# A transformer block on one core: who subtracts the low half of the second tile of exponentials

## The diff under test

In every unit, not only in odd ones, GpSimd subtracts the second tile (the columns from T on), and VectorE the first. TensorE waits for GpSimd's count in every unit, ahead of the last of its four matmuls. The subtraction of the even units' second tile thus moves from VectorE's row, which had 1024 elements a partition, to a row of its own on GpSimd.

```diff
@@ GpSimd, for each unit @@
-                if unit % 2:
-                    h = unit // 2
-                    pool.wait_ge(ehi_done, b * UN + unit + 1)
-                    pool.tensor_tensor(e_lo[:, 1, T:], e_f[:, 1, T:], f32(e_hi[:, 1, T:]), ALU.subtract
-                                       ).then_inc(elo_pool, 1)
+                pool.wait_ge(ehi_done, b * UN + unit + 1)
+                pool.tensor_tensor(e_lo[:, unit % 2, T:], e_f[:, unit % 2, T:], f32(e_hi[:, unit % 2, T:]), ALU.subtract
+                                   ).then_inc(elo_pool, 1)
@@ VectorE @@
         def low_half(n, parity):
 
             dve.wait_ge(ehi_done, n + 1)
-            cols = slice(0, T if parity else 2 * T)
-            dve.tensor_tensor(e_lo[:, parity, cols], e_f[:, parity, cols], f32(e_hi[:, parity, cols]),
+            dve.tensor_tensor(e_lo[:, parity, 0:T], e_f[:, parity, 0:T], f32(e_hi[:, parity, 0:T]),
                               ALU.subtract).then_inc(elo_done, 1)
@@ TensorE, product @@
-                    if part == 1 and kk == 1 and pair == 1:
-                        pe.wait_ge(elo_pool, b * H + h + 1)
+                    if part == 1 and kk == 1:
+                        pe.wait_ge(elo_pool, b * UN + unit + 1)
```

## The program it belongs to

```python
def reference(x, c, ...):
    m0, m1, m2, m3, m4, m5 = split(silu(c) @ ada_w + ada_b, 6)
    y = layer_norm(x) * (1 + m1) + m0
    q, k, v = split(y @ qkv_w + qkv_b, 3)              # 16 heads
    attn = softmax(q @ k.T / sqrt(36)) @ v
    x = x + m2 * (attn @ out_w + out_b)
    y = layer_norm(x) * (1 + m4) + m3
    x = x + m5 * (gelu(y @ w1 + b1) @ w2 + b2)
    return x
```

## The kernel as it stood

| | |
|---|---|
| median of three runs | 2202.51 us |
| profiled execution, its own time | 2200.64 us |
| its span in the trace | 2198.8 us |
| busy over the span: TensorE / VectorE / ScalarE / GpSimd | 2077.9 / 1124.2 / 1030.9 / 434.6 us |
| attention stretch, 136 to 1204 us (1068 us): TensorE / VectorE / ScalarE / GpSimd | 1009.95 / 833.84 / 742.54 / 354.14 us |
| share of VectorE in the chain that ended last, whole span | 7% |
| granted TensorE clock, mean of the profiled execution | 0.984 |

### One profiled run, no edit

One profiled execution on the slowest core, in us unless ns is written; L12 is line 12 of the kernel. 1 busy time (PEld: TensorE's weight loads), 2 busy tenths in 40 slices (PEclk: granted clock), 3 DMA queues, 4 the chain that ended last, 5 costly groups with the idle time before them and its releaser, 6 DMA issues.

```text
span 2198.8 us, 29587 instructions
## 1 busy us (share of the span) xinstructions
PE 2077.9 (95%) x11676; PEld 1722.5 (78%) x11676; DVE 1124.2 (51%) x1955; ACT 1030.9 (47%) x1329; POOL 434.6 (20%) x411
## 2 busy tenths in 40 slices
PE   5888999999999999999986899999999999999998
PEld 2556778787787877878763898889889888988897
DVE  3377777778778777787787232221131212222212
ACT  2147576766767667676676223132222323232311
POOL 0012233333333332323235110101001010101010
PEclk8999999999999999999998899999999999999999
DMA  8523333343333443334461501002020202020100
GB/s 245 171 84 110 120 105 116 111 130 125 116 120 96 133 139 112 108 101 123 135 192 38 173 1 48 29 17 60 1 76 1 76 1 76 1 76 1 42 13 22
DMA packets 118127, 189.20 MB, mean 86 GB/s; under 512 B 33450, under 2 KB 33450, under 8 KB 117468
## 3 DMA queue, kind: packets, MB, share of 16 engines
q1 hardware_dynamic: 117092, 181.40, 26.4%
q10 hardware_dynamic: 896, 5.90, 0.8%
HBM read 129.99 MB, written 56.74 MB: 85 GB/s over the span
## 4 chain that ended last, share of the span: by engine, by line
PE 77%; DVE 7%; ACT 3%; issue 3%; POOL 1%; DMA 1%; SPq 0%; ACTq 0%; POOLq 0%
PE mm L1421 29%; PE pv L1729 9%; PE pv L1579 7%; PE sct L1732 6%; PE scs L1732 6%; PE mm L1450 4%; PE mm L1482 4%; PE scs L1492 4%; PE sct L1629 4%; DVE rowneg L1105 2%; DVE e_lo L1262 1%; PE mm L452 1%; PE pv L1589 1%; ACT e_hi L987 1%; DMA ks<-qk_scr 1%
## 5 line engine op out<-in xcount | busy, mean ns | idle before, releaser
L1347 DVE TENSOR_TENSOR h_lo<-g_f,h_hi 128x512 fp32r<-128x512 f32 x144 | 105.1, 730 | 690.0 <-ACT h_hi L1046 690.0
L1105 DVE TENSOR_REDUCE rowneg<-scs 128x1 f32<-128x512 f32 x512 | 345.9, 682 | 200.0 <-PE scs L1492 199.8
L1043 ACT ACTIVATE g_f<-mm,b_sb 128x512 f32<-128x512 f32 x144 | 99.1, 688 | 671.4 <-PE mm L1421 671.4
L979 ACT ACTIVATE e_f<-sct 128x1024 f32<-128x1024 f32 x256 | 260.4, 1017 | 122.9 <-PE sct L1629 119.9
L782 POOL TENSOR_TENSOR e_lo<-e_f,e_hi 128x512 fp32r<-128x512 f32 x128 | 169.4, 1323 | 693.3 <-ACT e_hi L987 693.2
L1421 PE MATMUL mm<-z_hi,w_hi 128*128 128x512 f32 x720 | 285.2, 396 | 2.5 <-DVE z_lo L1255 2.0
L1421 PE MATMUL mm<-z_lo,w_hi 128*128 128x512 f32 x720 | 284.3, 395 | 0.0
L1729 PE MATMUL pv<-w_piece,h_hi 128*128 128x256 f32 x1024 | 279.0, 281 | 0.5 <-DVE h_lo L1347 0.5
L987 ACT ACTIVATE e_hi<-e_f 128x1024 fp32r<-128x1024 f32 x256 | 270.9, 1058 | 7.2
L1262 DVE TENSOR_TENSOR e_lo<-e_f,e_hi 128x1024 fp32r<-128x1024 f32 (+1 forms) x256 | 259.4, 1013 | 8.0 <-ACT e_hi L987 7.7
L1492 PE MATMUL scs<-ks,qs 108*128 108x512 f32 x512 | 222.2, 438 | 22.9 <-DVE rowneg L1105 16.5
(11 more groups left out here) (173 smaller groups left out, 4225.2 us busy)
## 6 DMA issues: line engine op xcount, KB each, us to landing
qk_scr<-dense SPq DMA_DIRECT2D x72, 512.0 KB, 3.1
qs<-qk_scr SPq DMA_DIRECT2D x192, 144.0 KB
ks<-qk_scr SPq DMA_DIRECT2D x192, 144.0 KB
xt<-in_x SPq DMA_DIRECT2D x36, 288.0 KB, 4.1
xn<-x SPq DMA_DIRECT2D x32, 288.0 KB, 6.7
xr<-x SPq DMA_DIRECT2D x32, 288.0 KB, 5.8
out_x<-xr SPq DMA_DIRECT2D x32, 288.0 KB, 2.1
res<-in_x SPq DMA_DIRECT2D x28, 288.0 KB, 6.4
```

The source lines that it names most:

```text
L979: act.activation(e_f[:, unit % 2, :].rearrange("p (k t) -> p k t", k=2), sct[:, :, :], ACT.Exp, scale=SCALE).then_inc(sct_free, 1)
L1105: dve.tensor_reduce(rowneg[:, t, q * HQ + i:q * HQ + i + 1], scs[:, tile % 2, :], AX_X, ALU.max, negate=True).then_inc(scs_free, 1)
L1347: dve.tensor_tensor(h_lo[:, j % 2, :], g_f[:, j % 2, :], f32(h_hi[:, j % 2, :]), ALU.subtract).then_inc(s["h_done"], 1)
```

## Timing with the edit

Slower: a run takes 0.87% more time than it did.

The change makes the kernel slower: 2220.45 us (median of 4 runs, 2215.57 to 2227.55) against 2202.43 us before (four runs), a ratio of 1.0087 with a 95% interval of 1.0056 to 1.0118. The profiled execution of after took 2215.57 us.

A forecast was written before the change was run, and what follows sets the result against it. TensorE was taken to bound the attention stretch, so only its waits for VectorE could be won: 12 us, less 2.5 us for waits on GpSimd, about 10 us gained, giving 2192.5 us, range 2184 to 2201.

The forecast's parts named there:

- TensorE bounds the stretch, and only its waits for VectorE can be won.: Attention, 136 to 1204 us: TensorE busy 1009.95 of 1068 us; its waits for VectorE total 34.1 us in 43 waits.
- VectorE's subtraction falls from 1230 to 796 ns.: In 128 even units, 1024 to 512 elements a partition: 434 ns less each, 55.6 us of VectorE's work.
- Of 43 waits shortened by 434 ns, two thirds are won, 12 us.: TensorE's waits for VectorE: shortening all would save 18.7 us; shorter waits and queues without even units reduce it to 12.
- The waits for the turned attention: TensorE's waits for VectorE's turned attention, 9.3 us, counted in the 34.1 us that the change could shorten.
- 796 ns is more than half of 1230, so I already count what running beside GpSimd seems to cost.: VectorE's halved subtraction in even units: its 796 ns was taken to include the cost of running beside GpSimd.
- TensorE's wait for GpSimd's part, now in every unit, costs some 2 us more.: Second condition in every unit: 2.5 us of waits in 128 units before, as much again, taking the gain to about 10.
- The way to the other side that the forecast named: Even units: GpSimd's subtraction delayed, TensorE stops 1641 ns twice a batch; 26 us lost against 12 won, 2217 us; slower: 0.10.

## Afterwards

### Why the prediction was wrong

It forecast 2192.5 us, faster, and the kernel takes 2220.45 us, slower by 0.87% (0.56 to 1.18%).

The main cause is the collision of GpSimd's new subtraction in unit 30 (the last even one of the 32 units of a batch) with the two normalisations that VectorE makes there for the batch after next. The pair went from 1.05 to 2.01 us at each of six turns between batches. The row maxima queued behind it came later, TensorE's wait for them went from 1.07 to 2.02 us, and TensorE's clock then fell at five of the six turns. In the profiled execution the turns cost 11.1 of the 16.4 us by which attention ended later. At the price of the one turn without a fall, 0.6 us, the six stalls are some 3.5 us of that (an estimate); the rest came where the clock fell. With only unit 30's subtraction divided between the engines, 8 of 128, the kernel took 2210.96 us, 1.0048 times before; with GpSimd held there until the normalisations had ended, 2206.48 us, 1.0009 times (0.9998 to 1.0019). In the whole change the same wait of GpSimd's takes the ratio from 1.0087 to 1.0030.

Step by step:

- *TensorE bounds the stretch, and only its waits for VectorE can be won.* This holds for what was won: the wait for VectorE's low halves of the exponentials fell from 14.1 to 7.5 us. The wait for its row maxima rose, from 10.7 to 17.1 us.
- *VectorE's subtraction falls from 1230 to 796 ns.* It fell to 782 ns.
- *Of 43 waits shortened by 434 ns, two thirds are won, 12 us.* Too large: with GpSimd's new subtractions left out and VectorE's short ones kept, the kernel took 2197.55 us, 6 us less than before (0.9971, 0.9959 to 0.9983). The waits for the turned attention, which the forecast also shortened, grew from 9.3 to 10.1 us.
- *"796 ns is more than half of 1230, so I already count what running beside GpSimd seems to cost."* This is the step that failed. It priced GpSimd's company for the one instruction that the diff changes, and put its price for VectorE's other instructions at nothing. In unit 30 the two normalisations had run beside an idle GpSimd, about 0.56 us each. The next one, in unit 31, already ran beside the subtraction that GpSimd made in that odd unit, and it took 0.94 to 0.97 us at each of the six turns. So the price could be read before the change. After it the normalisation rose from a mean of 651 to 894 ns and the low half of y, the input of the next projections, from 705 to 905 ns, 13.8 us in all. The low halves of y ran beside GpSimd's bias and residual adds, which now come after a subtraction in units 4 and 8 and so land later.
- *TensorE's wait for GpSimd's part, now in every unit, costs some 2 us more.* It rose from 2.5 to 4.7 us, as forecast. The way to the other side that the forecast named, a subtraction queued behind a residual add, gave 2217 us, near the outcome, but not by what happened: TensorE waited for VectorE, not for GpSimd.
- *TensorE's clock.* The forecast put it at nothing, without a reason. Where GpSimd stretched the pair and the clock stayed at 2.4 GHz, the turn cost 0.6 us; where the clock fell behind the stall, 2.0 to 2.2 us. Over the profiled execution TensorE was busy 2087.3 in place of 2077.9 us for the same matmuls. The fall is not certain at any one turn: in three kernels with the stretched pair it came at 12 of 18 turns, in two with GpSimd held until the pair had ended at 5 of 12, in three with GpSimd idle in unit 30 at none of 18. In the kernel after it also came twice inside a batch (near 293 and 706 us), behind a wait of 1.6 us for the turned attention, and attention fell 1.6 and 1.3 us further behind in these two batches. One such fall stands in the kernel without GpSimd's new subtractions too (near 560 us), so not every fall is the collision's.

The price of a normalisation beside GpSimd, in the kernel before, VectorE and then GpSimd:

```profile
666.38 1.05 DVE L1078 TENSOR_SCALAR xt<-xt,moments,rstd 128x576 f32<-128x576 f32 x2
...
669.69 0.96 DVE L1078 TENSOR_SCALAR xt<-xt,moments,rstd 128x576 f32<-128x576 f32 x1
```

```profile
669.05 1.28 POOL L782 TENSOR_TENSOR e_lo<-e_f,e_hi 128x512 fp32r<-128x512 f32 x1 [4.92 <-ACT e_hi L987]
```

How the two engines hold each other up is seen in the order of starts. Where VectorE's subtraction began at 710.59 us and GpSimd's 0.04 us later, VectorE took its usual time and GpSimd 1.80 us; where GpSimd began 0.56 us ahead, VectorE took 1.26 us (alone 0.68) and GpSimd its usual time. The kernel after:

```profile
710.59 0.69 DVE L1259 TENSOR_TENSOR e_lo<-e_f,e_hi 128x512 fp32r<-128x512 f32 x1
...
1115.27 1.26 DVE L1259 TENSOR_TENSOR e_lo<-e_f,e_hi 128x512 fp32r<-128x512 f32 x1
```

```profile
710.63 1.80 POOL L780 TENSOR_TENSOR e_lo<-e_f,e_hi 128x512 fp32r<-128x512 f32 x1 [6.83 <-ACT e_hi L985]
...
1114.71 1.27 POOL L780 TENSOR_TENSOR e_lo<-e_f,e_hi 128x512 fp32r<-128x512 f32 x1 [4.34 <-ACT e_hi L985]
```

So the one that came second was held for most of what was left of the first: GpSimd 0.52 of 0.65 us, VectorE 0.58 of 0.71 us. The row maxima, which read PSUM, are untouched: in the kernel after, 208 of them that ran wholly beside GpSimd had a mean of 0.685 us, 210 that ran alone 0.682 us. The statistics of the normalisation, which read one tile in SBUF, are untouched as well: 0.450 us for 11 beside GpSimd, 0.445 us for 21 alone. The Trainium skill, page "SBUF — State Buffer", section "Who interferes with whom", says the same: VectorE and GpSimd share one pair of SBUF ports, a VectorE instruction with two SBUF inputs, or a scalar-operand one in a mode that uses both ports, contends with GpSimd, and the one that issues first holds the pair for its whole length. By that section the normalisations, the low halves of y and the subtractions could collide, and the row maxima could not; the trace agrees in all four (2.01 against 1.05 us for the pair, 905 against 705 ns, 1.26 against 0.68 us, 0.685 against 0.682 us).

What stays open is the separate share of the low halves of y. With the subtractions of units 4, 8 and 30 given back to VectorE the ratio was 1.0017 (1.0006 to 1.0029); with the whole change and GpSimd held in unit 30 alone it was 1.0030 (1.0016 to 1.0044), and these intervals overlap. Nor is it shown why the first of these two kernels (2206.5 us) stays some 9 us above the one without GpSimd's new subtractions (2197.55 us). TensorE's waits for GpSimd's part, 5.0 against 1.7 us, are at most 3.3 us of it; VectorE's stretched subtractions in the remaining even units are a possible reason, not tested.

### What to carry to other kernels

Before work is moved to GpSimd, list what VectorE will be doing at that moment, not only what it gives up: here eight moved subtractions beside a pair of normalisations cost 0.48%, and moving them behind that pair brought the loss to 0.09% (-0.02 to 0.19%). By the rows here, VectorE's row maxima from PSUM and its statistics of one tile kept their length beside GpSimd; its normalisations, and its subtractions with both inputs in SBUF, did not. The mean length of a group mixes instructions that ran beside GpSimd with those that ran alone: the 651 ns of the normalisation before were 0.57 and 0.96 us, and the longer ones gave the price. Where TensorE is the bound, a wait that grows by one microsecond can cost about 2.1 us in place of 0.6, as at the turns here, when the clock falls behind it.

### What was not expected of the hardware

TensorE's clock fell, in the mean of 8 us, from 1.00 to 0.79 behind a wait of 2.02 us, at some turns and not at others of the same execution with the same busy time of 5.97 us. Holding GpSimd back removed the stretched pair, and the clock still fell at 5 of 12 turns, though the pair ran at its old 1.05 us and TensorE's wait for the row maxima was 1.07 us, as before; a second wait of 0.34 us behind it was new. Each such fall cost about 1.5 us. The four runs of the kernel after differ by 12 us, and the longer ones had the lower mean clock: 0.978 at 2215.57 and 2217.69 us, 0.974 at 2223.21, 0.971 at 2227.55.
